# Expert layers of an attention and mixture-of-experts kernel: three float16 passes with scales, or plain float32 matmuls

## The edit

The expert layers keep weights and activations as float32 and multiply them in plain float32 matmuls: one matmul where there were three. The class that split the weights is gone; `Weights` loads them as they are, the shared ones at the start of attention on the SyncE queue, the routed ones at the start of the shared stage on the ScalarE queue (8 experts x 4 transfers, issued before ScalarE's other work). The per-row scales, the high and low parts of x and of the hidden rows, and the float16 identity are gone. The turned rows that attention stores are float32, one part of the same number of bytes, stored one step earlier.

```diff
+class Weights:
+    def __init__(self, nc, ctx, s, n, tag):
+        sb = lambda m, sh: ctx.enter_context(nc.sbuf_tensor(tag + m, sh, F32))
+        self.gu = sb("gu", [P, n, s["LB"], 2 * s["F"]])
+        self.down = sb("down", [P, n, s["FB"], s["L"]])
...
+    def load(self, eng, e, gate, up, down):
+        F, FB, whole = self.F, self.FB, (self.FB - 1) * P
+        for k, w in enumerate((gate, up)):
+            eng.dma_start(self.gu[:, e, :, k * F:(k + 1) * F], w.rearrange("(c p) f -> p c f", p=P)).then_inc(self.loaded, 16)
+        eng.dma_start(self.down[:, e, 0:FB - 1, :], down[0:whole, :].rearrange("(c p) l -> p c l", p=P)).then_inc(self.loaded, 16)
+        eng.dma_start(self.down[0:self.last, e, FB - 1, :], down[whole:F, :]).then_inc(self.loaded, 16)
...
         @block.sync
         def _(sp):
+            load_shared(sp)
             sp.dma_start(gate_sb[:, :, :], gate_w.rearrange("(a p) e -> p a e", p=P)).then_inc(gate_loaded, 16)
...
             run_skewed(sp, H, [(0, load_c), (0, fill), (2, load_again), (5, store_x2), (6, store_xn),
-                               (8, store_xT), (1, load_kernel)], peeled=5)
+                               (7, store_xT), (1, load_kernel)], peeled=5)
...
-            run_skewed(pool, H, [beside(pool, split.load), beside(pool, split.reduce),
-                                 (1, rstd_of(0, q_moments, q_eps, q_rstd)),
+            run_skewed(pool, H, [(1, rstd_of(0, q_moments, q_eps, q_rstd)),
...
                 act.wait_ge(logits_done, n)
-                act.wait_ge(xT_lo_done, n)
-                act.activation(xnT[:, u, :], ps_t[:, :], ACT.Copy)
                 act.wait_ge(xT_stored[u], 16 * pair + 16)
-                act.activation(xT[:, u, 0, :], ps_t[:, :], ACT.Copy, scale=X_SCALE).then_inc(xnT_done, 1)
+                act.activation(xnT[:, u, :], ps_t[:, :], ACT.Copy).then_inc(xnT_done, 1)
...
-            def low_turned(pair, u):
-                dve.wait_ge(xnT_done, no(pair, u) + 2)
-                dve.scalar_tensor_tensor(xT[:, u, 1, :], xnT[:, u, :], X_SCALE, xT[:, u, 0, :], ALU.mult,
-                                         ALU.subtract).then_inc(xT_lo_done, 1)
...
                 for kb in range(LB):
-                    for n, (a, b) in enumerate(((0, gu_hi), (0, gu_lo), (1, gu_hi))):
-                        mm = pe.matmul(out, xT[:, x_slot(w), a, kb, :],
-                                       b[:, bass.ds(e, 1), kb, k * F:(k + 1) * F].rearrange("p a f -> p (a f)"),
-                                       start=(kb == 0 and n == 0), stop=(kb == LB - 1 and n == 2))
+                    mm = pe.matmul(out, xT[:, x_slot(w), kb, :],
+                                   gu[:, bass.ds(e, 1), kb, k * F:(k + 1) * F].rearrange("p a f -> p (a f)"),
+                                   start=(kb == 0), stop=(kb == LB - 1))
...
-                pe.wait_ge(h_lo_done, no(turn, w))
+                pe.wait_ge(hid_done, no(turn, w) + 2)
                 pe.wait_ge(hT_done, no(turn, w) + 1)
-                for part in range(2):
-                    for fb in range(FB):
-                        n = P if fb < FB - 1 else LAST
-                        mm = pe.transpose(ps_h[0:n, part, fb, :], h16[:, u, part, fb * P:fb * P + n], ident16[:, :])
+                for fb in range(FB):
+                    n = P if fb < FB - 1 else LAST
+                    mm = pe.transpose(ps_h[0:n, fb, :], hid[:, u, fb * P:fb * P + n], ident[:, :])
...
-                    for k, (a, b) in enumerate(((0, down_hi), (0, down_lo), (1, down_hi))):
-                        mm = pe.matmul(ps_y[:, u, :], hT[0:n, u, a, fb, :],
-                                       b[0:n, bass.ds(e, 1), fb, :].rearrange("p a f -> p (a f)"),
-                                       start=(fb == 0 and k == 0), stop=(fb == FB - 1 and k == 2))
+                    mm = pe.matmul(ps_y[:, u, :], hT[0:n, u, fb, :],
+                                   w_down[0:n, bass.ds(e, 1), fb, :].rearrange("p a f -> p (a f)"),
+                                   start=(fb == 0), stop=(fb == FB - 1))
...
+            if not last:
+                pe.wait_ge(weights.loaded, weights.EACH * (s["E"] if routed else 2))
...
+            if shared:
+                load_routed(act)
             act.sem_inc(hT_done, 2)
...
-                run_skewed(act, tiles, [(0, high_x), (2, keep_hT), (1, swish), (1, high), (2, result)])
+                run_skewed(act, tiles, [(0, high_x), (2, keep_hT), (1, swish), (2, result)])
...
-                dve.scalar_tensor_tensor(hid[:, u, :], ps_gu[u][:, 1, 0:F],
-                                         scales[:, bass.ds(e, 1), 1:2].rearrange("p a k -> p (a k)"),
-                                         gated[:, u, :], ALU.mult, ALU.mult).then_inc(hid_done, 1)
-                dve.wait_ge(hid_done, n + 2)
-                dve.tensor_reduce(hpeak[:, u, :], hid[:, u, :], AX.X, ALU.max, apply_absolute_value=True).then_inc(small, 1)
...
+                dve.tensor_tensor(hid[:, u, :], ps_gu[u][:, 1, 0:F], gated[:, u, :], ALU.mult).then_inc(hid_done, 1)
```

More of the change, by code:

```diff
@@ L37, in identities @@
     ident = ctx.enter_context(nc.sbuf_tensor("ident", [P, P], F32))
-    ident16 = ctx.enter_context(nc.sbuf_tensor("ident16", [P, P], F16))
     zeroed = ctx.enter_context(nc.semaphore("ident_zeroed"))
@@ L48, in _ @@
                                base=0, pattern=[[-1, P]], channel_multiplier=1).then_inc(drawn, 1)
[L50 to L54, removed]
     s["passed"] = ctx.enter_context(nc.semaphore("waits_passed"))
-    return ident, ident16
+    return ident
 def pass_waits(eng, s):
@@ L86, in run_skewed @@
         outside(step)
[L91 to L186, removed]
@@ new lines @@
+class Weights:
[3 more added lines that the diff above has]
+        self.down = sb("down", [P, n, s["FB"], s["L"]])
+        self.loaded = ctx.enter_context(nc.semaphore(tag + "w_loaded"))
+        self.F, self.FB, self.last = s["F"], s["FB"], s["F"] - (s["FB"] - 1) * P
+    EACH = 64
+    def load(self, eng, e, gate, up, down):
[4 more added lines that the diff above has]
+        eng.dma_start(self.down[0:self.last, e, FB - 1, :], down[whole:F, :]).then_inc(self.loaded, 16)
@@ L357, in attention @@
 def attention(nc, s, x, ctx_in, gate_w, kpad, x2_dram, xn_dram, xT_dram, xsort, logits, slots, tops, tile_expert,
-              ident, shared_w):
+              ident, load_shared):
     B, L, LB, H, HD, E, NT = (s[k] for k in ("B", "L", "LB", "H", "HD", "E", "SORTED_TILES"))
@@ L391, in attention @@
         xnT = sb("xnT", [P, 2, LB * P])
-        xT = sb("xT", [P, 2, 2, LB * P], F16)
         stats, moments = sb("stats", [P, 2, 2, 6]), sb("moments", [P, 2, 2, 2])
@@ L408, in attention @@
         y_done, prods_done, halved, halves_done, summed = (sem(n) for n in ("y", "prods", "halved", "halves", "summed"))
-        x2_done, xn_done, xn_turned, xnT_done, xT_lo_done = (sem(n) for n in ("x2", "xn", "xn_turned", "xnT", "xT_lo"))
+        x2_done, xn_done, xn_turned, xnT_done = (sem(n) for n in ("x2", "xn", "xn_turned", "xnT"))
         logits_done, logits_kept = sem("logits"), sem("logits_kept")
@@ L412, in attention @@
         block = c.enter_context(nc.Block())
[L417 to L426, removed]
         def rows_of(a, pair, u):
@@ L471, in store_xT @@
             def store_xT(pair, u):
-                sp.wait_ge(xT_lo_done, no(pair, u) + 2)
+                sp.wait_ge(xnT_done, no(pair, u) + 2)
                 pass_waits(sp, s)
-                sp.dma_start(xT_dram[bass.ds((2 * pair + u) * P, P), :], xT[:, u, :, :].rearrange("p a t -> p (a t)"))\
+                sp.dma_start(xT_dram[bass.ds((2 * pair + u) * P, P), :], xnT[:, u, :])\
                   .then_inc(xT_stored[u], 16)
@@ L684, in keep_turned @@
                 act.wait_ge(logits_done, n)
-                act.wait_ge(xT_lo_done, n)
-                act.activation(xnT[:, u, :], ps_t[:, :], ACT.Copy)
                 act.wait_ge(xT_stored[u], 16 * pair + 16)
-                act.activation(xT[:, u, 0, :], ps_t[:, :], ACT.Copy, scale=X_SCALE).then_inc(xnT_done, 1)
-            run_skewed(act, H, [(0, backwards), (1, high), (0, extend_k), beside(act, split.high),
+                act.activation(xnT[:, u, :], ps_t[:, :], ACT.Copy).then_inc(xnT_done, 1)
+            run_skewed(act, H, [(0, backwards), (1, high), (0, extend_k),
                                 (6, keep_turned), (1, extend_q)], peeled=5)
@@ L700, in _ @@
             dve.sem_inc(xn_done, 2)
-            dve.sem_inc(xT_lo_done, 2)
             dve.sem_inc(logits_kept, 2)
@@ L796, in weigh, with expert_tiles @@
                 return stage
-            run_skewed(dve, H, [(8, keep_logits), (1, products), beside(dve, split.scale_of), (2, weigh((0, 1))),
-                                (4, add_x), (0, read_x), (4, read_x2), (1, norm_q), (5, norm_x2), (2, weigh((2, 3))),
-                                (7, low_turned), beside(dve, split.peaks_of), beside(dve, split.low_of)], peeled=5)
```

(142 more changed lines are left out.)

## What the kernel has to compute

```python
x = x + xattn(ctx, ctx, layernorm(x), ssm_kernel, D, 8)      # long convolution, 32 heads
h = layernorm(x).reshape(-1, 512)
scores = softmax(h @ gate_w)
topk_w, topk_idx = top_k(scores, 2)
g = silu(einsum('td,edh->teh', h, w_gate)) * einsum('td,edh->teh', h, w_up)
routed = einsum('teh,ehd,te->td', g, w_down, comb)           # comb: topk_w at topk_idx
shared = silu(h @ sw_gate) * (h @ sw_up) @ sw_down
out = x + routed + shared
```

## Where the time went without the edit

| | us |
|---|---|
| time, median of 2 runs | 1596.3 |
| the profiled execution's own span | 1600.7 |
| TensorE busy | 1349.1 (84%) |
| TensorE weight loads | 1004.4 (63%) |
| VectorE busy | 1063.9 (66%) |
| ScalarE busy | 561.9 (35%) |
| GpSimd busy | 666.3 (42%) |

### One profiled run, no edit

One profiled execution on the slowest core, in us unless ns is written; L12 is line 12 of the kernel. 1 busy time (PEld: TensorE's weight loads), 2 busy tenths in 40 slices (PEclk: granted clock), 3 DMA queues, 4 the chain that ended last, 5 costly groups with the idle time before them and its releaser, 6 DMA issues. The chain is left out here.

```text
span 1600.7 us, 31862 instructions
## 1 busy us (share of the span) xinstructions
PE 1349.1 (84%) x9052; PEld 1004.4 (63%) x9053; DVE 1063.9 (66%) x2140; ACT 561.9 (35%) x989; POOL 666.3 (42%) x566
## 2 busy tenths in 40 slices
PE   1666788898888894379999998799999999997897
PEld 1666788898888894245555554466666666664454
DVE  2887899899999894566776666344444444443687
ACT  2122233333333321133343343244444444443222
POOL 3766699889999992123333332000000000000563
PEclk9787899899998997589999999899999999999899
DMA  4233456556565552445555655222222222222997
GB/s 142 84 116 85 120 151 168 140 159 169 139 165 155 156 138 91 141 151 193 192 192 194 192 195 173 67 84 87 79 85 85 79 87 84 79 88 74 304 319 246
DMA packets 110212, 225.78 MB, mean 141 GB/s; under 512 B 13664, under 2 KB 13664, under 8 KB 110176
## 3 DMA queue, kind: packets, MB, share of 16 engines
q1 hardware_dynamic: 94016, 170.16, 35.6%
q0 software_dynamic: 16160, 55.19, 10.2%
HBM read 130.76 MB, written 94.54 MB: 141 GB/s over the span
## 5 line engine op out<-in xcount | busy, mean ns | idle before, releaser
L598 PE MATMUL a_ps_y<-a_kv_hi,a_toep_hi 128*128 128x288 f32 x640 | 217.4, 340 | 102.1 <-DVE a_prods L794 52.9
L994 POOL DMA_INDIRECT l_g<-y_sorted,slots x64 | 64.3, 1005 | 526.8 <-POOLq L823 485.8
L1015 PE MATMUL e_ps_gu<-gu_hi,e_xT 128*128 x1152 | 282.3, 314 | 0.0
L598 PE MATMUL a_ps_y<-a_kv_lo,a_toep_hi 128*128 128x288 f32 x640 | 209.5, 327 | 0.0
L598 PEld LDWEIGHTS a_ps_y<-a_kv_hi,a_toep_hi 128*128 128x128 f32 x640 | 140.8, 220 | 109.5 <-issue 97.3
L598 PE MATMUL a_ps_y<-a_kv_hi,a_toep_lo 128*128 128x288 f32 x640 | 209.0, 326 | 0.0
L1015 PE MATMUL s_ps_gu<-shared_gu_hi,s_xT 128*128 128x352 f16 x768 | 190.5, 317 | 11.0 <-DMA s_xT<-xT_rows 11.0
L532 POOL TENSOR_TENSOR a_halves<-a_prods 128x512 f32<-128x512 f32 x128 | 185.7, 1464 | 11.3 <-DVE a_prods L794 9.9
L1015 PE MATMUL e_ps_gu<-gu_lo,e_xT 128*128 x576 | 180.6, 314 | 0.0
L518 POOL TENSOR_TENSOR a_kv_lo<-a_kv,a_kv_hi 128x2304 fp32r<-128x2304 f32 x32 | 164.3, 5135 | 22.0 <-ACT a_kv_hi L660 20.5
L1122 DVE SCALAR_TENSOR_TENSOR e_hid<-e_ps_gu,scales,e_gated 128x352 f32<-128x352 f32 x72 | 42.1, 584 | 172.2 <-PE e_ps_gu L1015 172.2
(11 more groups left out here) (182 smaller groups left out, 2744.6 us busy)
## 6 DMA issues: line engine op xcount, KB each, us to landing
x_sorted<-a_zero SPq DMA_DIRECT2D x72, 256.0 KB, 5.8
e_x<-x_sorted SPq DMA_DIRECT2D x72, 256.0 KB, 2.7
y_sorted<-e_y SPq DMA_DIRECT2D x72, 256.0 KB, 2.0
a_c_in<-in_ctx SPq DMA_DIRECT2D x32, 256.0 KB, 6.7
a_x_in<-in_x SPq DMA_DIRECT2D x32, 256.0 KB, 6.5
a_toep_hi<-kpad SPq DMA_DIRECT2D x32, 256.0 KB, 5.4
a_toep_lo<-kpad SPq DMA_DIRECT2D x32, 256.0 KB, 7.0
a_x_again<-in_x SPq DMA_DIRECT2D x32, 256.0 KB, 3.5
```

What stands on the lines that cost most here:

```text
L598: mm = pe.matmul(out, w[:, u, t], m[:, u, r, :].rearrange("p b n -> p (b n)"), start=(ib == 0 and k == 0), stop=(ib == lb and k == 2))
L994: pool.indirect_dma_start(out=g[:, m % SL, k, :], out_offset=None, in_=y_dram[:, :], in_offset=bass.IndirectOffsetOnAxis(ap=slots[:, k, t: ...
L1015: mm = pe.matmul(out, xT[:, x_slot(w), a, kb, :], b[:, bass.ds(e, 1), kb, k * F:(k + 1) * F].rearrange("p a f -> p (a f)"), start=(kb == 0 ...
```

## Forecast, written ahead of the run

The prediction took TensorE to set the time where the change acts. Routed 126, shared 60 and last 17, less 45 in attention, was given as net 158, so 1596 + 158 = 1754 us, 8 in 10 between 1710 and 1800.

## Measured

The kernel now needs 8.4% more time.

The changed kernel takes 1731.98 us (median of two runs, 1730.12 to 1733.84) against 1596.3 us before: ratio 1.0836, 95% interval 1.0802 to 1.087, slower by 8.4%. The profiled execution spans 1728.4 us, 127.7 more than before.

The account below looks back on a forecast made before the run.

Parts of the forecast that it names:

- the main term: Routed stage: each tile costs about 1.75 us more in float32, so 72 routed tiles add 126 us.
- a stall that the prediction named: Start of the shared stage: the burst of 17 MB of weights may eat some of the idle time; no size given.
- 256-column router product at half clock: Router trace: records start 0.4 us apart; at full clock 0.21 us, so 0.29 for 352 columns and 0.43 for 512.
- The shared stage: predicted +60 us: Shared stage: 48 tiles would add 84 us, taken as 60 because removed weight splitting and scale chain cause idle time.
- Attention: predicted -45 us net: Attention stage: losing weight pieces, low parts and late store gives back about 65 us; loading shared weights first takes 20.
- The last stage: predicted +17: Last stage: 16 tiles add up to 28 us, taken as 17 because TensorE is busy for only 102 of 127.
- The rival that the prediction named: Expert stages: float32 records run one column per cycle, tiles need 1.9 us less, time about 1310 us; chance of faster 0.03.
- The router's 0.4 us spacing: Router product's two records, 256 columns wide, start 0.4 us apart; the rival called this a start-up effect.

## Looking back

### Why the prediction was right

The time of 1731.98 us lies in the range of 1710 to 1800 us, and the direction and the main term were right. The rest of the sum was not, and that it landed in the range is partly luck. The prediction added up 158 us; the two profiled executions differ by 127.7. Attention came out 47 us better than forecast and the shared stage 22 us worse, the last stage 6 us better. The shared stage's excess is a stall that the prediction named without giving it a number: with that stall taken out the kernel took 1683.76 us, below the range.

**The main cause: a plain float32 product takes TensorE as long as four float16 passes, and there were three.** The prediction priced a float32 product from a 256-column router product at half clock (0.4 us a record, two records): 0.59 us at 352 columns and 0.86 us at 512, against 0.45 and 0.65 us for three float16 passes, so 1.75 us more for each tile, 126 us over the 72 routed tiles. Measured: 0.296 and 0.43 us a record, 8.08 us a tile where it was 6.3, and a routed stage of 590.6 us where it was 463.7, 126.9 more. TensorE was busy for 454.67 of 458 us there before and is for 581.12 of 582 us after, so nothing could hide it, and the 418 us of VectorE work that went away could not pay for it. The old kernel with a fourth float16 pass shows the price: the products of its routed stage run over 581.5 us, those of the float32 kernel over 577.4. The Trainium skill states the same in "FP8 and Floating Point Precision", section "TensorE Precision Notes": true FP32 takes four passes through the array. This case's trace agrees in time: two records a product, each of 0.296 us, twice the 0.15 us of a float16 pass.

**Weights loaded as they are cost TensorE nothing that shows.** A float32 weight load takes 190 ns against 98 ns, but it lies under a record of 296 ns or more.

**The shared stage: predicted +60 us, measured +82.** At 1.75 us a tile 48 tiles are 84 us. The prediction set 24 of that off against idle time. That was too little: TensorE idled for 43.9 us there before, 34.1 of them in 23 waits for VectorE's low part of the hidden rows. The longer products alone cover most of that: in the old kernel with a fourth float16 pass, where this work is still done, the wait is 6.3 us. But the change added a new stall of 43 us: ScalarE issues all 32 weight transfers before its first silu, each holds it for 0.5 to 4.4 us while the DMA engines are full, and TensorE, after 10 us of work, waits 39.2 us for the first hidden rows. With one expert's weights issued in each turn of the stage, TensorE idles for 7.6 us, the stage takes 378.5 us instead of 421.5, and the kernel 1683.76 us instead of 1731.98. So of the 82 us, 39 are passes that the idle time did not absorb and 43 are the stall.

**Attention: predicted -45 us net, measured -92.** This term was mis-sized. The prediction gave the weight pieces, the low parts and the late store 65 us together, without a working, less 20 us for loading the shared weights first. With the six pieces put back alone, attention is 84.0 us longer; with the low parts and the late store put back alone, 13.3 us. Together that is 97 us, 5 more than the gain, if the two add up; that leaves about 5 us for the loads ahead of everything, and the first product of attention does start at 27.0 us where it started at 22.7. No run moved the loads alone.

What was missed is one instruction: the reduction across partitions on GpSimd. It runs 0.37 us, but GpSimd stands still for some 6 us ahead of it and 7 us behind it, 82.7 us in twelve waits for six reductions. With a plain copy in its place the six pieces cost 15.1 us instead of 84.0. The rows to see it in were in the old trace, the waits of GpSimd for the peak reduction and for the instruction behind it:

```profile
POOL a_w_peak L147 <- issue: 42.5, 6, 11.7
POOL a_var_eps L506 <- issue: 42.4, 6, 7.4
```

The prediction didn't look at a 0.37 us instruction.

**The last stage: predicted +17, measured +10.8.** TensorE was busy for 102.2 of its 122.0 us before and is for 125.1 of 132.8 after: 23 us more of work, of which 12 went into idle time.

The rival that the prediction named, a float32 record at one column a cycle and a kernel of 1310 us, is out: a record of 352 columns takes 0.296 us, twice a float16 pass of the same width, all through the stage at full clock. The router's 0.4 us spacing was no start-up effect.

So the change removed 418 us of VectorE work and the reductions on GpSimd, gained 92 us in attention, and paid 126.9 + 82.0 + 10.8 = 219.7 us in the expert stages, where TensorE sets the time.

### What to carry to other kernels

Where TensorE is full, count its passes before anything else: three float16 passes, with the splitting work on engines that have room, need a quarter less of TensorE's time than a plain float32 product. Price an instruction by the time from the end of the one before it to the start of the one behind it on its engine, not by its own duration. Issue large weight loads in portions, not as a burst ahead of work that another engine waits for. And add up the errors of a forecast by term: two that cancel can put a wrong account inside the range.

### What the runs showed of the hardware

- A GpSimd reduction across partitions (PARTITION_ALL_REDUCE on 128x2 values) of 0.37 us costs the engine 13 to 14 us when it stands between TENSOR_TENSOR and TENSOR_SCALAR instructions. The trace shows configuration instructions on GpSimd's queue at the same line, twelve for six reductions. The Trainium skill, "GPSIMD Engine Reference", section "1.1 Terminology", says that ModifyPoolConfig loads a kernel library by DMA at run time. This fits the gaps, but no run here separates the loading from other costs. The lines of the reduction in the run with the pieces put back (duration ns min/median/max, first and last start):

```profile
L156 POOLq MODIFY_POOL_CONFIG  x12: 4/11/25, 39.6 to 620.7; - x12
L156 POOL PARTITION_ALL_REDUCE a_w_peak<-a_w_peaks x6: 372/372/373, 46.3 to 626.3; - x6
```

- The cost comes with the change between the two kinds of instruction, not with each reduction. In the shared stage of the kernel before, 24 more reductions stood among COPY and DMA instructions alone. The line has only 14 configuration instructions for all 30, none after 684.0 us, and of the 24 only the first waited on "issue" (10.3 us); a COPY starts right behind it.

```profile
L147 POOL PARTITION_ALL_REDUCE s_w_peak<-s_w_peaks x24: 350/360/371, 689.8 to 990.5; - x24
L147 POOLq MODIFY_POOL_CONFIG  x14: 7/11/16, 35.5 to 684.0; - x14
```

- In this kernel ScalarE could not run ahead of the DMA engines with its issues: 32 of them, 17 MB, held it from 579.18 to 630.3 us. In groups of four, 43 to 46 us apart, an issue held it for 0.4 to 1.1 us.
- A float32 weight load of 128x128 takes 190 ns, a float16 one 98 ns, yet the transposes in float32 (0.11 us a record) cost in sum what twice as many float16 ones did (0.055 us each).
